# Splitting row maxima by two reductions, and the maxima's unit ahead of the exponentials' in each slot

## The chip, the cores and the metric

One core of one Trainium2 chip runs the kernel. The metric is device time in microseconds (us), the median of several runs. Each core has five engines that work side by side, each through its own queue in order: TensorE (PE in the rows; PEld is its weight load), VectorE (DVE), ScalarE (ACT), GpSimd (POOL) and SyncE (SP), which here issues most DMAs. They wait for one another by semaphores.

## The reference

The input is x of 8 batches, 512 rows and 128 columns, in fp32. One layer is computed: causal attention with 16 heads of 8 columns and rotary embedding, a residual sum and a layer norm, then a linear layer whose input and weights are quantized to a small floating-point grid with a scale per block of 32, again a residual sum and a layer norm.

```
q, k, v = proj(wq, bq), proj(wk, bk), proj(wv, bv)
q, k = rope(q), rope(k)
att = softmax(where(causal, q k^T / sqrt(8), -1e10))
y = (att v) wp^T + bp
x = layernorm(x + y)
out = dequantized(mx_quantize(x)) @ dequantized(mx_quantize(w))^T + bias
x = layernorm(x + out)
```

## The kernel before

**Tiling.** A batch has 16 heads in four groups of four (g), and each group is ten slots of work (k), so that a place is written (g, k). A slot makes one PSUM bank of scores for the row maxima (`score_unit`, L490) and one bank of transposed scores for the exponentials (`softmax_bank`, L522). The maxima run ahead of the exponentials by two groups. Three banks (max_ps) serve the maxima, two (exp_ps) the exponentials, one collects the products with V, and two (misc_ps) go round among all other products of TensorE, in the order of the list `MISC` (L222).

**Maxima.** `row_maxima` (L807) reduces a bank on VectorE with one or two `tensor_reduce` operations into negmax, negated. At slot 9 of a group `split_maxima` (L826) makes two bf16 parts of the 16 maxima of a row: a copy rounded to bf16 (a CAST, L831) and, after a wait, the rest by a subtraction (L833). `turn_max` (L563) transposes the parts on TensorE, `max_rows` (L685) copies them from PSUM on ScalarE, and `send_max_rows` (L320) has SP write them by DMA into two rows of the stacked queries. So the product of softmax_bank already contains the scores less the maximum, and ScalarE only takes the exponential (`exponentials`, L693). GpSimd then zeroes what lies above the diagonal (`mask`, L1045), and `value_part` (L542) multiplies by V at slots 0, 2 and 6.

**Rotation.** For the batch after next, q is projected at (0, 5) and k at (1, 7). `swap` (L667) adds the bias and exchanges the two halves of 64 partitions, by two ScalarE operations. `rotate_cos` (L790) on VectorE, which also frees the misc bank, `rotate_sin` (L433) and `rotate_sum` (L438) on GpSimd follow. The result is cut into three bf16 parts: hi and mid on ScalarE (L677, L681), rest and lo on GpSimd (L444, L449). When lo is done SP writes the parts to DRAM (`write_parts`, L333) and later reads them back in stacked form. The maxima of the next batch's first group are sent behind the writing of the K parts.

**The rest of the layer.** `norm_y` (L835) divides y by the sums on VectorE. The output projection, the residual sum and the statistics follow, `deviation` (L1068) on GpSimd, `shift` (L866) on VectorE, which writes nmr, and `norm` (L706), four ScalarE operations in four slots. The quantization runs in `block_scales`, `over_scales`, `binades`, `magic`, `round_add`, `round_sub`, `lower` and `dequantize`, on VectorE and GpSimd. Norm 1 and the quantization belong to the batch before, norm 2 to the one before that.

**What sets the order.** Each engine's program is written out by hand: a loop over the batches, the groups and the slots. At each slot the engine does its regular work (TensorE in `body`, L611: the exponentials' unit, then the maxima's unit, then the product with V, then the misc work), and what the tables ACT_AT, DVE_AT and POOL_AT (L226 to L235) put there. GpSimd masks at odd slots. VectorE does the maxima first, then the split at slot 9, then norm_y, the cosine products, the residuals and the statistics.

Of the kernel before, what the change touches and what calls it, by code (L numbers as in the profile page):

```python
# [28 lines left out]
BF16 = mybir.dt.bfloat16  # L29
# [5 lines left out]
P = 128  # L35
# [14 lines left out]
def build_layer(nc, x, xT_in, proj_wT, ffn_w, bias_cols, bias_rows, tables, out):  # L50
# [14 lines left out]
    with ExitStack() as ctx:  # L65
        def sb(name, shape, dt=F32):
            return ctx.enter_context(nc.sbuf_tensor(name, shape, dt))
# [4 lines left out]
        def sem(name):  # L72
            return ctx.enter_context(nc.semaphore(name))
# [24 lines left out]
        ks = [sb(f"ks{i}", [P, NP, 2, T], BF16) for i in range(2)]  # L98
        val = [sb(f"val{i}", [P, NT, H, VW]) for i in range(2)]

        negmax = sb("negmax", [P, 2, 2, 2, NT])
        negmax_part = sb("negmax_part", [P, 2, 2, 2, 2, NT], BF16)
        maxrow = sb("maxrow", [32, 2, P], BF16)
        prob = [sb(f"prob{i}", [P, SLOTS, T]) for i in range(2)]
        ones_bf = prob[0][0:2 * NP, 0, 0:T // 2].bitcast(BF16)
# [58 lines left out]

        max_full = sem("max_full")
        max_done = sem("max_done")
        max_hi_done = sem("max_hi_done")
        max_split = sem("max_split")
        exp_full = sem("exp_full")
# [43 lines left out]
        def stacked_before(which, f):  # L213

            if which == 1 or is_at(f, 0, 1):
# [7 lines left out]
                ((1, 1), "y_back"), ((1, 3), "max"), ((1, 5), "project"), ((1, 7), "k"), ((1, 9), "y"),  # L223
                ((2, 4), "max"), ((2, 9), "y"), ((3, 3), "max"), ((3, 8), "xd"), ((3, 9), "y")]

        ACT_AT = {"q_swap": (0, 5), "k_swap": (1, 7), "y_back": (1, 1), "q_hi": (1, 2), "q_mid": (1, 6), "k_hi": (2, 4), "k_mid": (2, 9),  # L226
                  "xd": (3, 8), "norm1": [(2, 0), (2, 1), (2, 2), (2, 3)],
                  "norm2": [(0, 8), (0, 9), (1, 0), (1, 2)]}
        DVE_AT = {"stats2": (0, 2), "moments2": (0, 4), "q_cos": (0, 6), "shift2": (0, 8),
                  "stats1": (1, 6), "moments1": (1, 7), "k_cos": (1, 8), "shift1": (2, 0),  # L230
                  "block_scales": (2, 4), "binades": (2, 6), "magic": (2, 7), "lower": (3, 4)}
        POOL_AT = {"deviation2": (0, 5), "q_sin": (0, 7), "q_sum": (0, 8), "bias1": (1, 2), "q_rest": (1, 4), "q_lo": (1, 9),
                   "deviation1": (1, 8), "k_sin": (2, 0), "k_sum": (2, 1), "over_scales": (2, 4),
                   "k_rest": (2, 6), "k_lo": (3, 2), "add_even": (2, 7), "add_odd": (2, 9), "sub_even": (2, 9),
                   "sub_odd": (2, 9), "dequantize": (3, 4), "bias2": (3, 6)}  # L235

# [4 lines left out]
        def is_at(b, *ns):  # L241
            return b in ns
# [225 lines left out]
        def _(pe):  # L468
# [94 lines left out]
            def turn_max(b, g, use):  # L563

                pe.wait_ge(max_split, NG * b + g + 1)
                use.take(pe)
                nc.tensor.matmul(use.ps[0:32, 0:P],
                                 negmax_part[:, g % 2, :, :, :, :].rearrange("p s a q i -> p (s a q i)"),
                                 ident_bf[:, :], start=True, stop=True).then_inc(use.full, 1)

            def turn_y(b, g, use):
# [39 lines left out]
            def body(b, par):  # L611
                first = is_at(b, 0)
                order = dict(misc_order(b))

                for g in range(NG):
                    for k in range(SLOTS):
                        softmax_bank(b, g, k, par)
                        if g < 2:
                            score_unit(b, g + 2, k, par)
                        elif not is_at(b, B - 1):  # L620
                            score_unit(b + 1, g - 2, k, 1 - par)
                        if k in VALUES_AT and not (first and g == 0):
                            for j in VALUES_AT[k]:
                                if g == 0:
                                    value_part(b - 1, NG - 1, j, 1 - par)
                                else:
                                    value_part(b, g - 1, j, par)
                        what = order.get((g, k))
                        if what == "max":
                            turn_max(*((b, g + 1) if g < NG - 1 else (b + 1, 0)), misc_use(b, what, g))  # L630
                        if what == "y":
                            turn_y(*((b, g - 1) if g > 0 else (b - 1, NG - 1)), misc_use(b, what, g))
                        if what == "v":
                            token_rows(misc_use(b, "v"), xT[1 - par], wT[:, WV, :])
                        if what in ("q", "k"):
                            project_front(b + 2, misc_use(b, what), WQ if what == "q" else WK, par)
                        if what == "weights":
                            turn_weights(misc_use(b, "y_back"))
                        if what == "y_back":
                            turn_y_back(misc_use(b, "y_back"), misc_use(b, "y", 0))  # L640
                        if what == "project":
                            project_out(misc_use(b, "project"), misc_use(b, "y_back"))
                        if what == "xd":
                            turn_xd(b - 1, misc_use(b, "xd"))
                        if what == "linear":
                            linear(misc_use(b, "linear"), misc_use(b - 1, "xd"))
# [15 lines left out]
        def _(act):  # L662
# [1 line left out]
                use.filled(act)  # L664
                nc.scalar.activation(dst, use.ps[:, 0:width], ACT.Copy).then_inc(use.free, 1)  # L665

            def swap(f, use, which):  # L667

                use.filled(act)
                if not is_at(f, 0):  # L670
                    act.wait_ge(parts_out[which], PARTS_OUT[which] * f)
                for to, at in ((0, 64), (64, 0)):
                    last = nc.scalar.activation(rot_b[to:to + 64, which, :], use.ps[at:at + 64, :],  # L673
                                                ACT.Identity, bias=bcol[at:at + 64, which:which + 1])
                last.then_inc(swapped, 1)

            def split_hi(f, which):  # L677
                act.wait_ge(rotated, 2 * f + 1 + which)
# [56 lines left out]
            def body(b, par):  # L735
                order = dict(misc_order(b))
                for g in range(NG):
                    for k in range(SLOTS):
# [6 lines left out]
                        if k == 7 and not (is_at(b, 0) and g == 0):  # L745
                            copy_y(*((b, g - 1) if g > 0 else (b - 1, NG - 1)))
                        if has_front(b):
                            if (g, k) == ACT_AT["q_swap"]:
                                swap(b + 2, misc_use(b, "q"), 0)
                            if (g, k) == ACT_AT["k_swap"]:  # L750
                                swap(b + 2, misc_use(b, "k"), 1)
                            if (g, k) == ACT_AT["q_hi"]:
                                split_hi(b + 2, 0)
                            if (g, k) == ACT_AT["k_hi"]:
# [32 lines left out]
        def _(dve):  # L787
# [19 lines left out]
            def row_maxima(b, g, u):  # L807
                dve.wait_ge(max_full, SLOTS * NG * b + SLOTS * g + u + 1)
                bank, _ = max_bank(g, u)
                nm = negmax[:, g % 2, :, :, :]  # L810

                def reduce(to, scores):
                    return V.tensor_reduce(to, scores, X, ALU.max, negate=True)  # L813

                if u < 4:
                    p, h = u // 2, u % 2
# [9 lines left out]
            def split_maxima(b, g):  # L826

                n = NG * b + g + 1
                dve.wait_ge(max_done, SLOTS * n)
                hi, whole = negmax_part[:, g % 2, :, 0, :, :], negmax[:, g % 2, :, :, :]  # L830
                V.tensor_copy(hi, whole).then_inc(max_hi_done, 1)  # L831
                dve.wait_ge(max_hi_done, n)
                V.tensor_tensor(negmax_part[:, g % 2, :, 1, :, :], whole, hi, ALU.subtract).then_inc(max_split, 1)  # L833

            def norm_y(b, g, use):  # L835

# [93 lines left out]
                step(12, V.tensor_tensor(o, o, spread(scl), ALU.mult))  # L930

            V.memset(ks[0][:, :, 0, :].bitcast(F32), 0.0).then_inc(cleared_stacks, 1)
            dve.wait_ge(first_in, 16 * N_FIRST)
            dve.wait_ge(const_in, 16 * N_CONST)

# [281 lines left out]
```

## Time and profile before

| | |
|---|---|
| runs of the kernel, median (lowest to highest) | 431.32 us (430.35 to 431.39) |
| the profiled execution | 429.75 us |
| its span | 428.0 us |
| busy: TensorE, VectorE, ScalarE, GpSimd | 351.3, 350.4, 269.8, 257.7 us |
| one batch in the middle | 47.81 us |
| VectorE: reductions of the maxima, 448 | 215.8 us |
| VectorE: split of the maxima, 32 | 14.3 + 18.5 us |

The span is what the profile covers, without the start and end of the execution. Busy time is that of executing instructions; matmuls are pipelined, so TensorE's is not its work at its peak. Before about 41 us the kernel loads, projects two batches and computes the first maxima; from there to about 396 us the eight batches run; then the last batch's layer norms and linear layer are done alone.

### The profile page before, as it was taken

How to read it: one execution, taken by the hardware profiler on the slowest of the kernel's cores; microseconds unless marked ns; L12 is line 12 of the kernel's file. 1: busy time of each engine (PE TensorE's matmuls, PEld its weight loads, DVE VectorE, ACT ScalarE, POOL GpSimd, SP SyncE). 2: the span in 40 equal slices, each digit the busy share in tenths (PEclk: the TensorE clock that was granted, in tenths of full speed). 3: DMA queues.
4: the chain of work that ended last, by engine and by line, in shares of the span. 5: the costliest groups of instructions: out<-in, count | busy, mean ns of one | idle time of the engine just before them, and what ended most of it. 6: DMA issues, size and time to landing. Idle time of an engine off the chain costs nothing.

```text
span 428.0 us, 8169 instructions
## 1 busy us (share of the span) xinstructions
PE 351.3 (82%) x2817; PEld 184.0 (43%) x2817; DVE 350.4 (82%) x847; ACT 269.8 (63%) x526; POOL 257.7 (60%) x323
## 2 busy tenths in 40 slices
PE   4437999998979988998979988998979999987502
PEld 2113545553445543453445544453445555532301
DVE  3949998888979899888979898888978999853472
ACT  3420878676757876577757876577747676877121
POOL 7082556365875579466875579476864376539451
PEclk9757999999999999999999999999999999999955
DMA  4394701651047021651049111652046000000000
GB/s 162 104 143 116 110 16 35 134 97 38 2 105 131 6 64 37 124 81 61 4 106 118 18 62 39 130 74 64 2 104 110 27 1 3 28 26 26 0 25 26
DMA packets 27377, 27.41 MB, mean 64 GB/s; under 512 B 4072, under 2 KB 25192, under 8 KB 26664
## 3 DMA queue, kind: packets, MB, share of 16 engines
q1 hardware_dynamic: 25368, 25.31, 28.3%
q10 hardware_dynamic: 1968, 1.58, 1.9%
q8 instruction: 23, 0.38, 0.4%
q14 instruction: 18, 0.15, 0.1%
HBM read 17.96 MB, written 8.39 MB: 62 GB/s over the span
## 4 chain that ended last, share of the span: by engine, by line
PE 47%; DVE 23%; ACT 10%; DMA 7%; POOL 6%; issue 4%; SPq 3%; ACTq 0%; POOLq 0%; DVEq 0%
PE val_ps L557 12%; PE exp_ps L537 12%; DVE negmax L813 9%; PE max_ps L516 9%; PE misc L486 4%; ACT prob L698 4%; DMA qs<-maxrow 4%; PE max_ps L519 3%; ACT rot_b L673 3%; PE misc L479 3%; PE misc L472 3%; ACT x L710 2%; POOL rnd L1088 2%; DVE negmax_part L833 2%; POOL part L451 2%
## 5 line engine op out<-in xcount | busy, mean ns | idle before, releaser
L813 DVE TENSOR_REDUCE negmax<-max_ps 128x1 f32<-128x384 f32 (+2 forms) x448 | 215.8, 528 | 33.6 <-PE max_ps L519 31.9
L698 ACT ACTIVATE prob<-exp_ps 128x512 f32<-128x512 f32 x320 | 183.6, 594 | 69.8 <-PE exp_ps L537 66.7
L1058 POOL TENSOR_SCALAR_AFFINE_SELECT prob<-prob 128x512 f32<-128x512 f32 (+1 forms) x160 | 88.7, 558 | 119.1 <-ACT prob L698 118.4
L537 PE MATMUL exp_ps<-qs,ks 128*128 128x128 bf16 (+3 forms) x512 | 122.6, 302 | 20.0 <-ACT prob L698 13.9
L516 PE MATMUL max_ps<-ks,qs 128*128 128x384 bf16 (+3 forms) x512 | 125.1, 308 | 13.3 <-DMA ks<-k_parts 9.8
L557 PE MATMUL val_ps<-prob,val 128*32 128x512 f32 (+3 forms) x1024 | 88.6, 441 | 1.0 <-POOL prob L1058 1.0
L537 PEld LDWEIGHTS exp_ps<-qs,ks 128*128 128x128 bf16 x512 | 41.0, 97 | 102.9 <-ACT prob L698 73.4
L519 PE MATMUL max_ps<-causal_bf,ident_bf 128*128 128x256 bf16 (+1 forms) x320 | 82.2, 257 | 0.0
L516 PEld LDWEIGHTS max_ps<-ks,qs 128*128 128x128 bf16 x512 | 49.4, 99 | 35.5 <-issue 12.2
L710 ACT ACTIVATE x<-x,nmr,rstd 128x128 f32<-128x128 f32 x60 | 28.7, 487 | 31.2 <-DVE nmr L869 31.2
L519 PEld LDWEIGHTS max_ps<-causal_bf,ident_bf 128*128 128x128 bf16 x320 | 32.0, 100 | 19.9 <-issue 1.4
L557 PEld LDWEIGHTS val_ps<-prob,val 128*32 128x32 f32 x1024 | 22.2, 108 | 24.1 <-issue 21.3
L673 ACT ACTIVATE rot_b<-misc,bcol 64x512 f32<-64x512 f32 x32 | 21.9, 683 | 11.1 <-PE misc L479 7.2
L441 POOL TENSOR_TENSOR rot_a<-rot_a,rot_b 128x512 f32<-128x512 f32 x14 | 17.8, 1270 | 14.7 <-DVE rot_b L436 13.8
L479 PE MATMUL misc<-xT,wT 128*128 128x512 f32 x32 | 19.8, 712 | 8.2 <-DMA wT<-proj_wT 5.2
L1083 POOL TENSOR_TENSOR rnd<-xq,mag 128x512 f32<-128x512 f32 x15 | 19.5, 1301 | 6.8 <-DVE mag L899 5.0
L665 ACT ACTIVATE backT<-misc 128x512 f32<-128x512 f32 x16 | 9.6, 597 | 20.8 <-PE misc L472 20.7
L472 PE MATMUL misc<-tab,rnd 128*128 128x128 f32 x32 | 5.7, 305 | 20.3 <-DVE rnd L464 14.1
L704 ACT ACTIVATE y_raw<-val_ps 128x512 f32<-128x512 f32 x32 | 19.0, 594 | 3.4 <-PE val_ps L557 3.4
L472 PE MATMUL misc<-tab,y_raw 128*128 128x128 f32 x128 | 19.4, 274 | 0.3
L833 DVE TENSOR_TENSOR negmax_part<-negmax,negmax_part 128x16 bf16<-128x16 f32 x32 | 18.5, 579 | 1.1
L1088 POOL TENSOR_TENSOR rnd<-rnd,mag 128x512 f32<-128x512 f32 x15 | 19.1, 1293 | 0.1
(82 smaller groups left out, 378.8 us busy)
## 6 DMA issues: line engine op xcount, KB each, us to landing
ks<-k_parts SPq DMA_DIRECT2D x42, 128.0 KB, 4.9
q_parts<-part SPq DMA_DIRECT2D x24, 128.0 KB, 1.8
k_parts<-part SPq DMA_DIRECT2D x21, 128.0 KB, 1.8
qs<-q_parts SPq DMA_DIRECT2D x14, 192.0 KB
xT<-xT SPq DMA_DIRECT2D x8, 256.0 KB, 3.2
x_res<-x SPq DMA_DIRECT2D x8, 256.0 KB, 4.3
y<-x SPq DMA_DIRECT2D x8, 256.0 KB, 2.4
qs<-q_parts SPq DMA_DIRECT2D x14, 128.0 KB
```

What stands on the lines that cost most here:

```text
L472: last = nc.tensor.transpose(use.ps[:, i * P:(i + 1) * P], src(i), ident)
L479: nc.tensor.matmul(use.ps[:, :], wT[:, w, :], xT[par][:, :], start=True, stop=True)\
L516: nc.tensor.matmul(bank[:, at:at + width], qs[par][:, p, i * P:width], ks[par][:, p, s, 0:width], start=at == 0, stop=False, skip_group_ch ...
L519: nc.tensor.matmul(diagonal, ident_bf[:, :], mask, start=False, stop=True, skip_group_check=True).then_inc(max_full, 1)
L537: last = nc.tensor.matmul(exp_ps[k % 2][:, at:at + T - j * P], ks[par][:, p, s, j * P:(j + 1) * P], qs[par][:, p, j * P:T], start=True, st ...
L557: last = nc.tensor.matmul(val_ps[32 * c:32 * c + VW, j * P:T], val[par][:, j, 4 * g + c, :], pr, start=j == 0, stop=j == 2, skip_group_che ...
L673: last = nc.scalar.activation(rot_b[to:to + 64, which, :], use.ps[at:at + 64, :], ACT.Identity, bias=bcol[at:at + 64, which:which + 1])
L698: nc.scalar.activation(prob[g % 2][:, k, :], exp_ps[k % 2][:, :], ACT.Exp, scale=EXP_SCALE).then_inc(exp_done, 1)
L710: one = nc.scalar.activation(h[:, i, :], h[:, i, :], ACT.Identity, bias=nmr[:, which, i:i + 1], scale=rstd[:, which, i:i + 1])
L813: return V.tensor_reduce(to, scores, X, ALU.max, negate=True)
L1058: G.affine_select(out=at, in_=at, compare_op=ALU.is_ge, fill=0.0, base=0, pattern=pattern, channel_multiplier=-1).then_inc(masked, 1)
L1088: less = G.tensor_tensor(rnd[:, odd, :, :], rnd[:, odd, :, :], mag[:, odd, :, :], ALU.subtract)
```

## The change

Three things are changed. The split of the maxima: row_maxima no longer negates, and writes to every second fp32 element of rowmax, the other being zero from one memset at the start. The first reduction takes the maximum over a single element, read twice through a broadcast, negates, and writes bf16 values: one copy into the upper half of the fp32 beside the maximum, one where turn_max reads it. After a wait the second reduction adds the pair (maximum and negative rounded maximum), negates, and writes the second part as bf16. turn_max reads its 32 columns with a step of four bf16 elements. On TensorE the maxima's unit now stands ahead of the exponentials' unit in every slot. On ScalarE the two halves of each swap are put in two consecutive slots, and the steps behind them on VectorE, ScalarE and GpSimd get later places; the fourth norm2 goes from (1, 2) to (1, 4).

```diff
-        negmax = sb("negmax", [P, 2, 2, 2, NT])
-        negmax_part = sb("negmax_part", [P, 2, 2, 2, 2, NT], BF16)
+        rowmax = sb("rowmax", [P, 2, 2, 2, 2, 2 * NT, 2])
+        rowmax_bf = rowmax[:, :, :, :, :, :, :].bitcast(BF16)
...
-        ACT_AT = {"q_swap": (0, 5), "k_swap": (1, 7), "y_back": (1, 1), "q_hi": (1, 2), "q_mid": (1, 6), "k_hi": (2, 4), "k_mid": (2, 9),
+        ACT_AT = {"q_swap": [(0, 5), (0, 6)], "k_swap": [(1, 8), (1, 9)], "y_back": (1, 1), "q_hi": (1, 2), "q_mid": (1, 6), "k_hi": (2, 5), "k_mid": (2, 9),
                   "xd": (3, 8), "norm1": [(2, 0), (2, 1), (2, 2), (2, 3)],
-                  "norm2": [(0, 8), (0, 9), (1, 0), (1, 2)]}
-        DVE_AT = {"stats2": (0, 2), "moments2": (0, 4), "q_cos": (0, 6), "shift2": (0, 8),
-                  "stats1": (1, 6), "moments1": (1, 7), "k_cos": (1, 8), "shift1": (2, 0),
+                  "norm2": [(0, 8), (0, 9), (1, 0), (1, 4)]}
+        DVE_AT = {"stats2": (0, 2), "moments2": (0, 4), "q_cos": (0, 7), "shift2": (0, 8),
+                  "stats1": (1, 6), "moments1": (1, 7), "k_cos": (2, 0), "shift1": (2, 0),
...
-        POOL_AT = {"deviation2": (0, 5), "q_sin": (0, 7), "q_sum": (0, 8), "bias1": (1, 2), "q_rest": (1, 4), "q_lo": (1, 9),
-                   "deviation1": (1, 8), "k_sin": (2, 0), "k_sum": (2, 1), "over_scales": (2, 4),
+        POOL_AT = {"deviation2": (0, 5), "q_sin": (0, 8), "q_sum": (0, 9), "bias1": (1, 2), "q_rest": (1, 4), "q_lo": (1, 9),
+                   "deviation1": (1, 8), "k_sin": (2, 1), "k_sum": (2, 2), "over_scales": (2, 4),
...
-                                 negmax_part[:, g % 2, :, :, :, :].rearrange("p s a q i -> p (s a q i)"),
+                                 rowmax_bf[:, g % 2, 1, :, :, :, 3].rearrange("p s a m -> p (s a m)"),
...
-                        softmax_bank(b, g, k, par)
                         if g < 2:
                             score_unit(b, g + 2, k, par)
                         elif not is_at(b, B - 1):
                             score_unit(b + 1, g - 2, k, 1 - par)
+                        softmax_bank(b, g, k, par)
...
-                for to, at in ((0, 64), (64, 0)):
+                for h in halves:
+                    to, at = 64 * h, 64 - 64 * h
                     last = nc.scalar.activation(rot_b[to:to + 64, which, :], use.ps[at:at + 64, :],
                                                 ACT.Identity, bias=bcol[at:at + 64, which:which + 1])
-                last.then_inc(swapped, 1)
+                if 1 in halves:
+                    last.then_inc(swapped, 1)
...
+                            for h in range(2):
+                                if (g, k) == ACT_AT["q_swap"][h]:
+                                    swap(b + 2, misc_use(b, "q"), 0, (h,))
+                                if (g, k) == ACT_AT["k_swap"][h]:
+                                    swap(b + 2, misc_use(b, "k"), 1, (h,))
...
-                    return V.tensor_reduce(to, scores, X, ALU.max, negate=True)
+                    return V.tensor_reduce(to, scores, X, ALU.max)
...
+                whole = rowmax[:, g % 2, 0, :, 0, :, :]
+                twice = whole[:, :, :, 0:1].rearrange("p s m (a o) -> p a s m o", a=1)\
+                    .broadcast_to([P, 2, 2, 2 * NT, 1])
                 dve.wait_ge(max_done, SLOTS * n)
-                hi, whole = negmax_part[:, g % 2, :, 0, :, :], negmax[:, g % 2, :, :, :]
-                V.tensor_copy(hi, whole).then_inc(max_hi_done, 1)
+                V.tensor_reduce(rowmax_bf[:, g % 2, :, :, 0, :, 3], twice, X, ALU.max, negate=True)\
+                    .then_inc(max_hi_done, 1)
                 dve.wait_ge(max_hi_done, n)
-                V.tensor_tensor(negmax_part[:, g % 2, :, 1, :, :], whole, hi, ALU.subtract).then_inc(max_split, 1)
+                with nc.allow_low_precision(reason="the middle part of a maximum split in parts"):
+                    V.tensor_reduce(rowmax_bf[:, g % 2, 1, :, 1, :, 3], whole, X, ALU.add, negate=True)\
+                        .then_inc(max_split, 1)
...
+            V.memset(rowmax[:, :, :, :, :, :, :], 0.0).then_inc(rowmax_cleared, 1)
+            dve.wait_ge(rowmax_cleared, 1)
```

## Rows read from the trace of the kernel before

**Rows 1.** The page's first section: busy us (share of span) of each engine, instructions.
```profile
PE 351.3 (82%) x2817; PEld 184.0 (43%) x2817; DVE 350.4 (82%) x847; ACT 269.8 (63%) x526; POOL 257.7 (60%) x323
```

**Rows 2.** Busy time in stretches: us, PE, PEld, DVE, ACT, POOL, PEclk, DMA, GB/s.
```profile
242.98:290.79 47.81, 42.57 (x354) 22.53 (x353) 42.46 (x104) 33.49 (x66) 32.66 (x41) 1.00 0.33 69
...
338.00:378.00 40.00, 39.15 (x344) 20.83 (x346) 37.03 (x100) 28.38 (x58) 22.82 (x33) 1.00 0.06 16
```

**Rows 3.** TensorE's waits, 147.14 to 290.79: total us, times, longest us.
```profile
PE exp_ps L537 <- ACT prob L698: 5.7, 9, 1.1
PE misc L472 <- POOL rnd L464: 3.7, 3, 1.2
PE exp_ps L537 <- DMA qs<-maxrow: 3.4, 4, 0.9
PE misc L472 <- DVE y_tok L842: 1.3, 2, 0.6
...
PEld max_ps L516 <- DVE negmax L813: 4.9, 12, 0.6
```

**Rows 4.** The page's costliest groups, ScalarE: busy us, mean ns | idle before.
```profile
L698 ACT ACTIVATE prob<-exp_ps 128x512 f32<-128x512 f32 x320 | 183.6, 594 | 69.8 <-PE exp_ps L537 66.7
...
L673 ACT ACTIVATE rot_b<-misc,bcol 64x512 f32<-64x512 f32 x32 | 21.9, 683 | 11.1 <-PE misc L479 7.2
```

**Rows 5.** VectorE's groups by form, whole span: busy us, mean ns | idle before.
```profile
L813 DVE TENSOR_REDUCE negmax<-max_ps 128x1 f32<-128x512 f32 x128 | 83.4, 683 | 20.2 <-PE max_ps L519 19.7
...
L813 DVE TENSOR_REDUCE negmax<-max_ps 128x1 f32<-128x128 f32 x128 | 35.8, 280 | 0.0
L833 DVE TENSOR_TENSOR negmax_part<-negmax,negmax_part 128x16 bf16<-128x16 f32 x32 | 18.5, 579 | 1.1
L831 DVE CAST negmax_part<-negmax 128x16 bf16<-128x16 f32 x32 | 14.3, 448 | 1.1
```

**Rows 6.** Durations of two lines, ns: minimum/median/maximum, first and last start.
```profile
L833 DVE TENSOR_TENSOR negmax_part<-negmax,negmax_part x32: 174/549/1103, 35.5 to 378.7; 128x16 bf16<-128x16 f32 x32
...
L881 DVE TENSOR_REDUCE amax<-x x8: 675/677/687, 108.3 to 407.5; 128x16 f32<-128x512 f32 x8
```

**Rows 7.** Timelines of VectorE and GpSimd near 102: start us, us, operation.
```profile
102.65 1.10 DVE L833 TENSOR_TENSOR negmax_part<-negmax,negmax_part 128x16 bf16<-128x16 f32 x1
...
102.56 1.16 POOL L451 TENSOR_TENSOR part<-rot_b,part 128x512 bf16<-128x512 f32 x1
```

**Rows 8.** The chain that ended last, 242 to 249: start us, us, what.
```profile
242.98 0.68 ACT rot_b L673
...
244.39 0.75 DVE rot_a L793
...
246.29 1.09 DVE negmax_part L833
...
248.48 0.14 DVE nmr L869
```

**Rows 9.** Timeline of VectorE after the K projection: start us, us, operation.
```profile
243.52 0.69 DVE L813 TENSOR_REDUCE negmax<-max_ps 128x2 f32<-128x512 f32 x1 [0.32 <-PE max_ps L519]
```

**Rows 10.** ScalarE's waits, 147.14 to 290.79: total us, times, longest us.
```profile
ACT prob L698 <- PE exp_ps L537: 23.0, 31, 1.1
ACT x L710 <- DVE nmr L869: 10.1, 6, 2.5
```

**Rows 11.** The chain that ended last, 263 to 270, across a batch's end.
```profile
263.22 1.57 POOL part L451
...
266.87 1.77 DMA qs<-maxrow
...
269.07 0.22 PE max_ps L516
```

**Rows 12.** The chain that ended last, 281 to 283.
```profile
281.15 0.81 DVE negmax_part L831
...
281.98 0.55 DVE negmax_part L833
```

## What the change will do to the time

> **What bounds the kernel now.** I read the page's busy shares first, then the busy time of whole batches, then the waits of TensorE in the repeating part, then the chain of work that ended last. The page puts TensorE and VectorE level at 82% [rows 1], so neither share decides anything; the stage does. From one K projection to the next is one batch, 47.81 us with 42.57 us of TensorE work [rows 2]. The 5.2 us without TensorE work are what can be won in a batch, unless work itself becomes shorter. The waits over three such batches name where they fall [rows 3]: exponentials' banks that ScalarE has not emptied (5.7 us), the transposes of the dequantized rows (3.7 us), the row maxima that arrive late by DMA (3.4 us), and the transposes that need y_tok (1.3 us). The weight-load row beside them shows something else that is used below: 12 times the maxima's unit stood before a bank that VectorE had not yet emptied, 4.9 us in all.
>
> The chain tells what stands behind these waits. **Stall A**, after the K projection: ScalarE swaps two halves (from 242.98), VectorE does k_cos at 244.39, a maximum, the split with a subtract of 1.09 us, norm_y, a maximum, and only then the shift at 248.48 [rows 8]. ScalarE waits for that shift (nmr) in every batch, 10.1 us in six waits of which each batch has two [rows 10]; its exponentials stand behind it in its queue, and TensorE behind those. **Stall B**, at the end of a batch: GpSimd's long queue ends in k_lo (263.22), SP then writes the K parts, and only behind them sends the next maxima, which land 1.77 us after issue at 268.6 [rows 11]. **Stall C**, in the next group: split 0.81 and 0.55 us [rows 12], then norm_y, while TensorE waits for y_tok.
>
> **The split.** It is a CAST of 448 ns and a subtract of 579 ns in the mean, 32 times [rows 5], for 16 elements per partition. Such a size should be far cheaper: the subtract's shortest is 174 ns, its longest 1103 [rows 6]. The trace shows what stretches it: at 102.65 it lasts 1.10 us, to 103.75, and the GpSimd operation beside it runs from 102.56 to 103.72 [rows 7]; both end together. A VectorE tensor_reduce over SBUF does not do so: the amax reduction, eight times, lasts 675 to 687 ns [rows 6] with the same neighbours.
>
> The new pair are reductions with 32 inputs each. From 128 to 512 inputs a reduction goes from 280 to 683 ns [rows 5], 1.05 ns for each input; extended to 32 inputs that is 280 - 96 x 1.05 = 179 ns. The ends: nothing in the trace reduces so little or writes single bf16 elements eight bytes apart, so I take 0.17 us (the subtract's shortest) and 0.28 us (the 128-input reduction) as bounds, and 0.18 us as nearest. The pair with the wait between costs 0.40 us instead of about 1.06, so 0.66 us less, 21 us of VectorE over 32 splits. Only what lies in a stall counts.
>
> The Trainium skill, VectorE: DVE Perf Modes, section on the perf-mode tier table, speaks against the exchange: a copy of fp32 has a two-per-cycle mode, a reduction never has. By that rule the first step loses at most the price of its extra inputs, about 0.03 us by the slope above, an estimate; the sum would move by 1 us. The Trainium skill, SBUF — State Buffer, section "SBUF: two separate sides", says that a VectorE operation in a two-port mode or with two SBUF inputs and GpSimd exclude each other for a whole instruction; the subtract at 102.65 agrees with its 1.10 us.
>
> **Stall A, worked out.** From the score reduction at 243.52 [rows 9] to the end of the shift at 248.62 VectorE has no gap but 0.17 us. The same work in the new order is: two maxima, split, norm_y, a maximum, k_cos, shift. The split loses 1.09 + 0.45 - 0.40 = 1.15 us. The condition is that the second half of the K swap is done when VectorE comes to k_cos. VectorE needs about 0.65 + 0.65 + 0.40 + 0.5 + 0.65 = 2.85 us first, thus 246.4. ScalarE needs, from the projection's end at 242.95, some 0.55 us until the exponentials' bank is full (two units' matmuls of 0.22 us [rows 11] and the mask), then two exponentials and two halves, 2 x 0.594 + 2 x 0.683 = 2.55 us [rows 4], thus 246.05. It is just enough; the half swap hides behind the maxima, at a margin of 0.3 us. So nmr comes 1.15 us earlier, plus the vanished gap: 1.2 us. Behind it ScalarE alternates normalization and exponential without a gap, so TensorE gets the 1.2 us. k_sin and k_sum move behind GpSimd's mask of (2, 1); k_sum then ends some 1.2 us later against the shifted plan, but k_hi, moved one slot, still finds it done. k_rest comes within 0.3 us of its old place in the plan. SP's order is untouched.
>
> **Stall B.** GpSimd's queue from the first rounding add to k_lo has no gap and starts on VectorE's magic numbers, which hang on norm1. It moves up by the same 1.2 us, so A's gain survives here, and stall B stays. The exchange of maxima's unit and exponentials' gives one thing more: at (0, 0) TensorE can do the maxima's unit while the rows are in flight. A unit of 0.22 us [rows 11] and its shorter mask, 0.3 us, fit in the 0.85 us of each such wait [rows 3]: 0.3 us per batch. Elsewhere the exchange moves TensorE's work against no wait, but it makes ScalarE's banks fill one unit later; I take nothing there, and the bad end is the last rival.
>
> **Stall C.** The split at 281.15 falls from 1.36 to 0.40 us [rows 12]. Against it q_cos, moved a slot later, now lies before set_values, and the half swaps, q_sin and q_sum are later; VectorE filled its old place while waiting, so about 0.25 us is lost. The fourth norm2 moves from (1, 2) to (1, 4), which frees ScalarE for 0.4 us before q_hi. TensorE's wait of about 0.65 us (1.3 us in two) [rows 3] goes, but ScalarE's norm2 keeps its place after shift2: 0.5 us, between 0 and 0.65.
>
> **The rest.** The memset of 256 elements and its wait stand before the first loads have landed: nothing; uncovered it would cost 0.3 to 0.7 us once, between the 128- and 512-input reductions. The transposition of the parts now loads 32 columns eight bytes apart. No row shows such a load; between nothing and one more score matmul step of 0.22 us, 32 times, up to 7 us. I take nothing, as only 32 columns are loaded.
>
> **The sum.** 1.2 + 0.3 + 0.5 = 2.0 us in each of the five batches that have all three stalls (1 to 5), 10 us. Batches 0, 6 and 7 have little to give: the stretch from 338 to 378 has 39.15 us of TensorE work in 40.00 [rows 2]. I give them 1 us together. The span goes from 428.0 to 417.0 us, the profiled execution from 429.75 to 418.75. The median of the runs is 431.32, 1.57 above that execution; taking the same 11 us from it gives 420.3 us.
>
> **Rivals.** (1) *Stall B swallows A.* If GpSimd's queue, now with k_sin and k_sum behind a mask, is late by itself, the 1.2 us of A return as a longer wait for the maxima. Then 0.3 + 0.5 remain, five times, 4 us: 427.3 us. For it: the queue has no gap before k_lo. Against it: its start hangs on VectorE's numbers, and k_rest is moved by only 0.3 us. Chance 0.17.
>
> (2) *The change does not do what it says:* the reductions wait for GpSimd like the old pair. The stalls stay, and only the exchange's 0.3 us and some of C remain, 2 us: 429.3 us. The even length of the amax rows speaks against it. Chance 0.07.
>
> (3) *Score-first starves ScalarE,* the slower one. Today a maxima's unit that waits for its bank has the exponentials' unit already behind it; changed, the exponentials' unit waits too. Such waits are 4.9 us in three batches, 1.6 us a batch at four places [rows 3], to which four units of 0.3 us are added, 2.8 us a batch. If ScalarE or its followers end last at all of them, six batches lose 17 us against 11 won: 437 us. It decides from the point where ScalarE has no slack there. Against it stand 23.0 us in 31 waits of ScalarE for TensorE in three batches [rows 10], slack of 0.7 us each, and a faster split that shortens the bank waits. Chance 0.12.
>
> **How the numbers follow.** The forecast has 0.64. A measurement can tell about 0.3% here, 1.3 us. Faster by more than that: 0.64 + 0.15 of (1) + 0.03 of (2) = 0.82. The same: 0.02 + 0.04 = 0.06. Slower: (3), 0.12. The best case has 1.5 us in A, the whole 0.85 in B and 0.65 in C, 15 us, with 2.3 us in the others: 414 us, and 413 with a split at its lower bound. Upwards the range takes in (1), (2) and a load that costs something: 429.5. Left out are (3) and the tails, 0.2.
>
> **What would show it.** Right, if both split reductions last 0.17 to 0.20 us with no long ones, whatever GpSimd does; if ScalarE's waits for nmr shrink by over a microsecond in stall A; if TensorE's waits for y_tok are gone; if the wait for the maxima at (0, 0) is shorter and has a maxima's unit ahead of it; and if a batch is about 45.8 us. Wrong, if the reductions vary up to a microsecond (2), if the waits for maxima or dequantized rows grow (1), if ScalarE's waits for TensorE grow at the places where VectorE holds the banks (3), or if k_cos waits long for the second half.

## The result and the profile after

The changed kernel takes 417.47 us (median, 416.85 to 418.27), the kernel before 430.99 us beside it: a ratio of 0.9689, 95% interval 0.9666 to 0.9711, 13.4 us less. The forecast was 420.3 us, in a range of 413.0 to 429.5. The profiled execution took 418.27 us with a span of 415.8, so 12.2 us of span are gone. Runs more than 1.5% above the fastest of the same kernel count as slow and are left out of every ratio; below this concerns only the run with the dequantization ahead of k_lo.

The split first. These are VectorE's groups by form in the changed kernel (busy us, mean ns | idle before), and the durations of the two lines in ns (minimum/median/maximum), to be held against [rows 5] and [rows 6]:

```profile
L838 DVE TENSOR_REDUCE rowmax<-rowmax 128x32 bf16<-128x32 f32 x32 | 7.2, 225 | 1.1
L842 DVE TENSOR_REDUCE rowmax<-rowmax 128x16 bf16<-128x32 f32 x32 | 6.2, 194 | 1.1
...
L838 DVE TENSOR_REDUCE rowmax<-rowmax x32: 220/224/230, 36.0 to 366.4; 128x32 bf16<-128x32 f32 x32
L842 DVE TENSOR_REDUCE rowmax<-rowmax x32: 191/194/197, 36.3 to 366.7; 128x16 bf16<-128x32 f32 x32
```

Thirty-two of each, and not one is stretched: 21 of the 64 lie wholly inside a 512-element GpSimd operation, and they last no longer than the others. Then a batch, and the waits in three batches, changed kernel (143.59 to 279.71), for TensorE and ScalarE, to be held against [rows 2], [rows 3] and [rows 10]:

```profile
234.33:279.71 45.38, 42.56 (x355) 22.65 (x354) 39.62 (x103) 33.96 (x66) 32.61 (x40) 1.00 0.34 72
...
PE misc L473 <- POOL rnd L465: 3.0, 3, 1.0
PE max_ps L517 <- DVE rowmax L818: 2.1, 6, 0.4
PE exp_ps L538 <- DMA qs<-maxrow: 1.6, 3, 0.6
PE exp_ps L538 <- ACT prob L702: 0.2, 1, 0.2
...
PEld max_ps L517 <- DVE rowmax L818: 17.7, 27, 1.2
...
ACT prob L702 <- PE exp_ps L538: 25.0, 36, 1.3
ACT x L714 <- DVE nmr L879: 3.9, 6, 0.7
```

A batch takes 45.38 us instead of 47.81, with the same 42.56 us of TensorE work. The wait for exponentials' banks fell from 5.7 to 0.2 us, that for y_tok is no longer among TensorE's waits, ScalarE's wait for nmr fell from 10.1 to 3.9, and the longest from 2.5 to 0.7. In stall A the chain that ended last now reads so (start us, us, what), where [rows 8] had the subtract with 1.09 us and k_cos ahead of it:

```profile
237.04 0.23 DVE rowmax L838
...
237.30 0.20 DVE rowmax L842
...
238.59 0.75 DVE rot_a L798
239.34 0.44 DVE nmr L879
```

TensorE's work is the same in both kernels, so landmarks in it can be compared. These are the starts of the K projection and of the four transpositions of maxima, as differences in us, in one middle batch of each kernel; S, O and H are the runs below with the split alone, the order alone and the half swaps alone. The other middle batches agree with these within 0.05 us, but for one each in before, S, O and H, which is 0.2 to 0.6 us longer: there TensorE waits for the maxima's DMA at (1, 0), in the row of stall C.

| stretch | before | S | O | H | all three |
|---|---|---|---|---|---|
| K projection to (2, 4): stall A | 9.29 | 8.05 | 9.21 | 7.72 | 7.70 |
| (2, 4) to (3, 3) | 9.51 | 9.23 | 9.86 | 9.52 | 9.76 |
| (3, 3) to (0, 3): stall B | 12.96 | 13.26 | 12.40 | 12.94 | 12.69 |
| (0, 3) to (1, 3): stall C | 11.86 | 11.03 | 11.96 | 11.01 | 11.07 |
| (1, 3) to the K projection | 4.20 | 4.43 | 4.14 | 4.20 | 4.16 |
| batch | 47.82 | 46.00 | 47.57 | 45.39 | 45.38 |

Stall A gave 1.59 us, stall C 0.79, stall B 0.27, and 0.25 us were lost between A and B. The columns S and H already show what the prediction did not see.

### The profile page after: what moved, and what is told of

It reads as the page before. It is cut to its first block, busy times and chain, and to the rows that moved or that the text cites. A ratio compares the mean times of both kernels' runs of the same rounds, so it can differ in the third digit from the quotient of the medians.

```text
span 415.8 us, 8171 instructions
## 1 busy us (share of the span) xinstructions
PE 352.5 (85%) x2817; PEld 185.4 (45%) x2817; DVE 332.5 (80%) x848; ACT 271.9 (65%) x526; POOL 257.4 (62%) x323
## 4 chain that ended last, share of the span: by engine, by line
PE 48%; DVE 23%; ACT 8%; DMA 7%; POOL 7%; SPq 3%; issue 3%; ACTq 1%; POOLq 0%; DVEq 0%
PE val_ps L558 12%; PE max_ps L517 11%; DVE rowmax L818 10%; PE exp_ps L538 10%; PE misc L487 5%; ACT prob L702 4%; PE max_ps L520 4%; DMA qs<-maxrow 3%; PE misc L473 3%; ACT x L714 3%; POOL rnd L1100 3%; PE misc L480 2%; POOL part L452 2%; DMA fw<-ffn_w 2%; DMA ks<-k_parts 2%
## 5 line engine op out<-in xcount | busy, mean ns | idle before, releaser
L818 DVE TENSOR_REDUCE rowmax<-max_ps 128x1 f32<-128x384 f32 (+2 forms) x448 | 214.4, 528 | 33.3 <-PE max_ps L520 30.9
L702 ACT ACTIVATE prob<-exp_ps 128x512 f32<-128x512 f32 x320 | 186.2, 595 | 76.9 <-PE exp_ps L538 74.0
L517 PEld LDWEIGHTS max_ps<-ks,qs 128*128 128x128 bf16 x512 | 44.2, 99 | 94.6 <-issue 45.2
L538 PEld LDWEIGHTS exp_ps<-qs,ks 128*128 128x128 bf16 x512 | 46.3, 98 | 38.4 <-ACT prob L702 16.9
L473 PE MATMUL misc<-tab,y_raw 128*128 128x128 f32 x128 | 20.4, 283 | 1.2
L452 POOL TENSOR_TENSOR part<-rot_b,part 128x512 bf16<-128x512 f32 x14 | 18.3, 1308 | 0.0
```

The source lines that it names most:

```text
L452: eng.tensor_tensor(part[:, which, 2, :], rot_b[:, which, :], part[:, which, 1, :], ALU.subtract).then_inc(lo_done, 1)
L473: last = nc.tensor.transpose(use.ps[:, i * P:(i + 1) * P], src(i), ident)
L517: nc.tensor.matmul(bank[:, at:at + width], qs[par][:, p, i * P:width], ks[par][:, p, s, 0:width], start=at == 0, stop=False, skip_group_ch ...
L538: last = nc.tensor.matmul(exp_ps[k % 2][:, at:at + T - j * P], ks[par][:, p, s, j * P:(j + 1) * P], qs[par][:, p, j * P:T], start=True, st ...
L702: nc.scalar.activation(prob[g % 2][:, k, :], exp_ps[k % 2][:, :], ACT.Exp, scale=EXP_SCALE).then_inc(exp_done, 1)
L818: return V.tensor_reduce(to, scores, X, ALU.max)
```

## The experiments

The edits are shown shortened; what does not matter for the point is left out of a line.

**The split alone.**

```
-  V.tensor_copy(hi, whole)
-  V.tensor_tensor(part[1], whole, hi, subtract)
+  V.tensor_reduce(parts[0], twice, max, negate)
+  V.tensor_reduce(parts[1], whole, add, negate)
```

> The kernel before with the split by two reductions alone; order of units and swaps as before. Theory (the split carries the gain): in stall A the shift's chain loses 1.54 - 0.42 = 1.1 us, in stall C TensorE's wait of 0.6 us for y_tok goes; about 1.7 us in each of batches 1 to 5 and 1 us in the others, 9 to 10 us in all: 421 to 422 us. K's cosine product still comes before the split, so nothing else moves. Rival (the parts work only together, because the shift stays behind the long K swap): the gain in A stays under 0.5 us a batch, and the time is 426 us or more. Rival 2 (GpSimd's queue takes the gain back at the batch's end): waits for the maxima grow by a microsecond a batch, 426 to 427 us.

Measured: 421.84 us, 0.9782 of before (0.9762 to 0.9802), 9.4 us less by the ratio. The theory held: the table has 1.24 us in stall A and 0.83 in C, of which 0.23 are lost again before the next K projection. In stall A the two reductions lie inside the GpSimd mask beside which the old CAST lasted 0.49 us. Timelines of VectorE and GpSimd in this run (start us, us):

```profile
240.58 0.23 DVE L834 TENSOR_REDUCE rowmax<-rowmax 128x32 bf16<-128x32 f32 x1
240.84 0.20 DVE L838 TENSOR_REDUCE rowmax<-rowmax 128x16 bf16<-128x32 f32 x1
...
240.41 0.64 POOL L1066 TENSOR_SCALAR_AFFINE_SELECT prob<-prob 128x512 f32<-128x512 f32 x1 [1.00 <-ACT prob L699]
```

Of all 64 reductions of the split here, 41 lie wholly inside a 512-element GpSimd operation, and the longest lasts 0.23 us.

**The order alone.**

```
-  softmax_bank(b, g, k, par)
   score_unit(...)
+  softmax_bank(b, g, k, par)
```

> The kernel before with the maxima's unit ahead of the exponentials' alone. Theory: only the wait for the maxima at the head of a batch is covered, 0.3 us in each of five batches, and the wait of 0.6 us at the group after the K swap; 428.5 to 430 us. Rival (the order starves ScalarE where VectorE holds the banks): slower than before, 433 us or more, with ScalarE's waits for the exponentials' banks well over the 23 us in three batches of before. Rival 2 (the order is what brings most of the gain): 424 us or less.

Measured: 430.09 us, 0.9971 (0.9957 to 0.9984), 1.3 us less. It wins 0.56 us a batch in stall B, where a maxima's unit now runs during the wait, and loses 0.35 between (2, 4) and (3, 3), where VectorE lags and the exponentials' unit waits behind the maxima's. The first rival is real but small; ScalarE's waits for TensorE rose to 26.9 us, and the time did not.

**The half swaps alone**, with their tables.

```
-  "q_swap": (0, 5), "k_swap": (1, 7), ... "q_cos": (0, 6), "k_cos": (1, 8)
+  "q_swap": [(0, 5), (0, 6)], "k_swap": [(1, 8), (1, 9)], ... "q_cos": (0, 7), "k_cos": (2, 0)
```

> The kernel before with the swaps in two slots each, and the tables that go with them, alone; old split, old order. Theory: the K cosine product moves behind the split, the sum on VectorE's path to the shift stays, only its wait of 0.17 us goes; in stall C the cosine product is put into the path to the shift, 0.3 us lost. No change within 1.5 us: 430 to 432 us. Rival (the long swap on ScalarE is itself a large part of stall A): 427 us or less. Rival 2 (the later rotation is late for GpSimd's queue): 434 us or more.

Measured: 420.40 us, 0.9749 (0.9729 to 0.9768), 10.8 us less. My theory, no change, fell. The first rival's time came, 427 us or less, but not its reason, as will be seen. The old split is still in this kernel, and the trace shows what became of it. Timelines of VectorE, then of GpSimd, in stall A of this run (start us, us), and the durations of the two old lines:

```profile
238.17 0.18 DVE L835 CAST negmax_part<-negmax 128x16 bf16<-128x16 f32 x1
238.38 0.17 DVE L837 TENSOR_TENSOR negmax_part<-negmax,negmax_part 128x16 bf16<-128x16 f32 x1
...
238.57 0.64 POOL L1062 TENSOR_SCALAR_AFFINE_SELECT prob<-prob 128x512 f32<-128x512 f32 x1 [0.65 <-ACT prob L701]
239.18 1.16 POOL L451 TENSOR_TENSOR part<-rot_b,part 128x512 bf16<-128x512 f32 x1
...
L837 DVE TENSOR_TENSOR negmax_part<-negmax,negmax_part x32: 174/178/1217, 36.2 to 368.1; 128x16 bf16<-128x16 f32 x32
...
L835 DVE CAST negmax_part<-negmax x32: 174/176/1268, 35.9 to 367.9; 128x16 bf16<-128x16 f32 x32
```

With k_cos moved behind it, the split stands at 238.17 to 238.55, ahead of GpSimd's mask at 238.57. In the kernel before, ScalarE's long swap and k_cos put it beside that mask and q_lo, as in [rows 7]. In the batch of [rows 8], where the subtract of 1.09 us follows at 246.29, the timelines of VectorE and GpSimd read so:

```profile
245.77 0.49 DVE L831 CAST negmax_part<-negmax 128x16 bf16<-128x16 f32 x1
...
245.60 0.63 POOL L1058 TENSOR_SCALAR_AFFINE_SELECT prob<-prob 128x512 f32<-128x512 f32 x1 [1.01 <-ACT prob L698]
246.20 1.16 POOL L451 TENSOR_TENSOR part<-rot_b,part 128x512 bf16<-128x512 f32 x1
```

The median of the subtract fell from 549 to 178 ns without a change to the operation. The same happens in stall C, where the split now falls into a gap between q_sin, which ends at 272.40, and the mask, which starts at 273.58. So the split and the half swaps take away the same collision, one by an operation that does not care for GpSimd, the other by moving the old one out of its way. That is why both columns, S and H, win nearly the same in A and C.

The rival's reason, the long swap on ScalarE itself, is out for stall A. From the start of the K projection to the end of the shift it is 6.71 us before (241.91 to 248.62), 5.47 with the split alone, which keeps the long swap, and 5.14 here. From there to (2, 4) it is 2.58 us in all three. So the stall hangs on VectorE's way to the shift: on it the split takes 0.39 us instead of 1.61, and the swap's own part is the wait of 0.17 us ahead of k_cos, which is gone.

**Split and order**, swaps as before.

```
   "k_swap": (1, 7), "k_cos": (1, 8)   # as before
+  two reductions; score_unit ahead of softmax_bank
```

> Split and order changed, swaps and tables as before. Theory (parts add up): the split's 9 to 10 us and the order's 1.5 to 2 us, 419 to 420.5 us, so the swaps are worth 2 to 3 us in the whole change. Rival (the swaps carry nothing): the same as the changed kernel, 417 to 418 us. Rival 2 (order and swaps belong together): the order loses without them, 423 us or more.

Measured: 418.72 us, 0.9713 (0.9694 to 0.9731), 12.4 us less, somewhat more than the 10.7 of its two parts and just below the expected range. What the swaps add to it, 0.4 to 1.0 us by the ratios of the changed kernel, is nearer to the first rival's nothing than to the 2 to 3 us of the theory.

**Split and swaps**, order as before.

```
-  score_unit(...); softmax_bank(...)
+  softmax_bank(...); score_unit(...)
```

> Split and swaps changed, order of the units as before. Theory: what is missing against the changed kernel is the order's worth, 0.3 us a batch at the head of a batch and a little at the group after the K swap; 419 to 420 us. Rival (the order is worth nothing): 417 to 418 us, with the wait for the maxima at the head of a batch as short as in the changed kernel. Rival 2 (order and swaps belong together): 422 us or more.

Measured: 418.77 us, 0.9724 (0.9705 to 0.9744), 11.9 us less. In three batches TensorE's waits for the maxima were 3.2 us in four waits, against 1.6 in three in the changed kernel: the order's part, as expected, and worth 0.9 to 1.5 us by the ratios.

**Order and swaps**, the old split.

```
-  V.tensor_reduce(...); V.tensor_reduce(...)
+  V.tensor_copy(hi, whole); V.tensor_tensor(part[1], whole, hi, subtract)
```

> Order and swaps changed, the split by copy and subtract as before. Theory: without the shorter split stalls A and C stay, only the head of a batch is won; 427 to 430 us, and the split's two operations again vary between 0.17 and about 1.2 us with GpSimd's operations beside them. Rival (order and swaps bring most of the gain, the split little): 421 us or less.

Measured: 419.14 us, 0.9729 (0.9708 to 0.9750), 11.7 us less. The theory missed by 8 us or more, for the reason found in the half swaps alone; the rival named the result. The gains of the parts are 9.4, 1.3 and 10.8 us, 21.5 us added up; the whole is 13.4. Split and swaps alone would add to 20.2, and give 11.9 together, so some 8 us are one and the same stall, won twice. In a middle batch the reductions win nothing on top of order and swaps: from one K projection to the next it is 45.29 to 45.34 us here, with the old split, and 45.36 to 45.38 in the changed kernel. A part of what is left between the two runs lies between the K projections at 58.12 and 99.02, where a subtract of 1.21 us still makes TensorE wait 0.7 us for y_tok.

**q_lo one slot earlier.** In the changed kernel the shift of stall A is itself stretched. Timelines of VectorE and GpSimd there:

```profile
239.26 0.51 DVE L879 SCALAR_TENSOR_TENSOR nmr<-mv,rstd 128x4 f32<-128x4 f32 x1
...
238.59 1.16 POOL L452 TENSOR_TENSOR part<-rot_b,part 128x512 bf16<-128x512 f32 x1
```

The shift ends at 239.77, q_lo at 239.75. The edit to the changed kernel:

```
-  "q_lo": (1, 9)
+  "q_lo": (1, 8)
```

> The changed kernel with GpSimd's last Q part (q_lo) moved one slot forward, from (1, 9) to (1, 8), so that it runs ahead of the mask of (1, 9). In the changed kernel the shift behind the K cosine product lasts 0.51 us at 239.26 and ends with q_lo (238.59 to 239.75). Theory (the shift, with two SBUF inputs, waits for GpSimd's operation): it lasts about 0.18 us, and stall A loses 0.3 us in each of five batches; 415.5 to 416.5 us. Rival (the shift's length has another cause, or what is won is taken back by GpSimd's queue at the end of the batch): 417 to 418 us.

Measured: 415.85 us, 0.9653 (0.9637 to 0.9669), against 0.9689 and 0.9704 for the changed kernel in two other groups of runs: 1.6 to 2.2 us less. The shift has become short (timeline of VectorE in this run):

```profile
238.83 0.15 DVE L879 SCALAR_TENSOR_TENSOR nmr<-mv,rstd 128x4 f32<-128x4 f32 x1
```

**q_lo earlier, with the old split.** Order and swaps changed, copy and subtract, and the same move.

```
-  V.tensor_reduce(...); V.tensor_reduce(...);   "q_lo": (1, 9)
+  V.tensor_copy(...); V.tensor_tensor(...);     "q_lo": (1, 8)
```

> Order and swaps changed, the split by copy and subtract as before, and q_lo one slot earlier on GpSimd, as in the run e7_lo_early. There GpSimd is busy without a gap from about 1.9 us before the split to 1.2 us after its start, so the old split must collide again in stall A. Theory (the moved swaps won their time by taking the old split out of GpSimd's way, the reductions by not caring): the copy or the subtract in stall A lasts 0.6 to 1 us again, and the time is 420 to 423 us, slower than the same without the move (419.1), although the move made the changed kernel faster by 1.6. Rival (the swaps won by ScalarE's order, the split's length plays no part): the move is worth the same as in the changed kernel, 417 to 418 us.

Measured: 416.84 us, 0.9677 (0.9656 to 0.9699), 2.2 us less by the ratio than without the move. The theory missed and the rival's time came, but the run says nothing for the rival's reason: the collision that I wanted to provoke did not happen. VectorE and GpSimd in stall A of this run:

```profile
236.46 0.17 DVE L835 CAST negmax_part<-negmax 128x16 bf16<-128x16 f32 x1
236.67 0.18 DVE L837 TENSOR_TENSOR negmax_part<-negmax,negmax_part 128x16 bf16<-128x16 f32 x1
...
236.40 0.20 POOL L1074 TENSOR_TENSOR vpe<-mv,eps 128x4 f32<-128x4 f32 x1
236.68 1.06 POOL L1076 TENSOR_TENSOR rstd<-vpe,half 128x4 f32<-128x4 f32 x1
```

GpSimd is busy all the time, but with operations on four elements. The subtract and the power start together, so this pair decides little. Later in the same run a CAST lies wholly inside a power that is already running, and takes its shortest time:

```profile
325.25 0.17 DVE L835 CAST negmax_part<-negmax 128x16 bf16<-128x16 f32 x1
...
324.56 1.02 POOL L1076 TENSOR_TENSOR rstd<-vpe,half 128x4 f32<-128x4 f32 x1
```

So it is not GpSimd's being busy that stretches the split, but its 512-element operations. A run in which the moved-out old split is pushed back into one of these was not made.

**The changed kernel again**, as the base of the next two.

```
   (no edit)
```

> The changed kernel once more, beside the others of this call: 417 to 418 us, the base for the next two.

Measured: 417.27 us, 0.9704 (0.9681 to 0.9727).

**Maxima ahead of the K parts.** q_lo early, and in SP's program:

```
-  write_parts(sp, b + 2, 1)
   send_max_rows(sp, b + 1, 0, ...)
+  write_parts(sp, b + 2, 1)
```

> The run e7_lo_early with SP sending the maxima of the next batch's first group ahead of writing the K parts, instead of behind. Theory of stall B (the maxima are copied at 252.4 and wait only in SP's queue behind k_lo, until 257.3): TensorE's wait at the head of a batch, 0.5 us in each of five batches, goes; 412.5 to 414 us. Rival (the K parts written later delay the next stacking, or the next wait ends just as late): 415.5 to 416.5 us, no gain.

Measured: 413.88 us, 0.9617 (0.9592 to 0.9643). TensorE's waits for the maxima in three batches fell from 1.7 to 0.4 us. The reading of stall B, that the maxima stood behind k_lo in SP's queue, holds.

**Dequantization ahead of k_lo**, on top of that.

```
-  "k_lo": (3, 2)
+  "k_lo": (3, 5)
```

> The run e10_maxima_first with k_lo moved on GpSimd from (3, 2) to (3, 5), behind the dequantization. Theory (TensorE's other wait of stall B, 1.0 us for the dequantized rows in each of five batches, is k_lo's 1.6 us ahead of them in GpSimd's queue): that wait goes, 4 to 5 us less than e10_maxima_first: 408 to 410 us. Rival (the dequantization then waits for VectorE's lower step, or the K parts are late for the stacking): 411 us or more.

Measured: 433.24 us, from 427.21 to 437.87 in 12 runs; 0.9998 (0.9965 to 1.0031). The theory missed by more than 20 us. In the traced run, one of 435.09 us, the wait for the dequantized rows is gone, but a new one has come at (1, 0), for the maxima, 9.4 us in three batches. SP's timeline, the chain that ended last, and stretches behind it (us, PE, PEld, DVE, ACT, POOL, PEclk, DMA, GB/s):

```profile
224.78 1.30 SPq L342 DMA_DIRECT2D k_parts<-part  x3
226.12 0.45 SPq L319 DMA_DIRECT2D xT<-xT  x1
226.66 2.20 SPq L371 DMA_DIRECT2D qs<-q_parts  x6
228.90 1.33 SPq L362 DMA_DIRECT2D qs<-ks  x2
230.31 1.29 SPq L326 DMA_DIRECT2D qs<-maxrow  x2
...
230.98 8.87 DMA qs<-maxrow
...
240.00:241.00 1.00, 1.00 (x9) 0.16 (x8) 0.00 (x0) 0.68 (x2) 0.00 (x0) 0.78 1.19 127
241.00:242.00 1.00, 1.00 (x7) 0.13 (x2) 0.00 (x0) 0.30 (x1) 0.00 (x0) 0.50 1.00 97
...
244.00:245.00 1.00, 1.00 (x11) 0.26 (x9) 0.69 (x1) 0.97 (x3) 1.00 (x2) 1.00 0.16 32
```

The later k_lo pushes the K parts to 224.78, and with them the Q stacking, directly ahead of the next maxima. These land 8.87 us after issue instead of 1.77 [rows 11]. TensorE stands for 3.5 us, and behind that its granted clock falls to 0.50 (1.2 GHz) by 241, and is back at 1.00 at 244.

**K parts later still**, behind the maxima of group 1:

```
   send_max_rows(sp, b, 1, ...)
   load_residual(sp, b - 1)
+  write_parts(sp, b + 1, 1)
   stack(sp, b + 1, 1 - par, 1)
...
-  write_parts(sp, b + 2, 1)
```

> The run e11_dequantize_first with SP writing the K parts later still: behind the maxima of the next batch's group 1, just before they are read back, instead of ahead of the Q stacking and these maxima. In e11 TensorE waited 3 us in each batch at (1, 0), for maxima that landed late behind the K parts and the two stackings on the DMA queue. Theory (k_lo behind the dequantization is sound, only SP's order spoiled it): the wait for the maxima at (1, 0) goes, and so does the 1.0 us for the dequantized rows; 408 to 411 us. Rival (the DMA engines themselves are full at that place, or the K stacking is then late for the maxima's unit of the next batch): 416 us or more.

Measured: 406.14 us (405.15 to 407.12), 0.9423 (0.9399 to 0.9448), the fastest of all, and 2 us below the expected range. The same transfers in another order, then, cost nothing that TensorE waits for. The waits of TensorE in three batches (140 to 272) are down to one row, and both waits of stall B are gone:

```profile
PE max_ps L517 <- DVE rowmax L818: 2.1, 6, 0.4
```

A batch takes 43.17 us (from the K projection at 184.87 to the next at 228.04), close to the 42.09 us of TensorE's work in it.

## Why the prediction came out right, and where it did not

**What bounds the kernel** held. No engine's share decided; the stalls did, in the places named, and TensorE's work in a batch stayed at 42.56 us.

**The split** was taken at 0.18 us for each operation. It took 0.225 and 0.194, inside the bounds of 0.17 and 0.28, though the first is above the 0.20 named as a sign of being right. That they do not care for GpSimd held, for the 21 here and the 41 in the split alone that lie inside a 512-element operation, so rival (2) is out. But the row that I took this from could not show it. The amax reductions do not have "the same neighbours": beside seven of the eight GpSimd does nothing (around the one at 251.97 it stands still from 251.90 to 253.23), and beside the one at 383.02 a mask runs for its first 0.1 us. As far as that row goes, the conclusion came true by luck.

**Stall A** was forecast at 1.2 us and gave 1.59. (1.15 us and the gap of 0.17 are 1.32; the sum went on with 1.2.) VectorE came to k_cos at 238.57 and the second half swap ended just before 238.59, so the margin of 0.3 us was used up, and nothing more. From the start of the K projection to the end of the shift it is 5.44 us instead of 6.71: 1.27 us, the size forecast. In this the shift is stretched by q_lo to 0.51 us, a new wait that the sum had not; q_lo early took it away. The other 0.32 us come behind the shift: from its end to (2, 4) it is 2.58 us in the four runs with the old order of the units, and 2.25 or 2.26 in all with the new one. There the prediction had taken nothing for the exchange, and most of it is lost again on the way to (3, 3).

**The cause put behind stall A's gain** was only half of it, and this is the step that failed: "the same work in the new order ... the split loses 1.09 + 0.45 - 0.40" took the old split's length as a property of the operation at any place, and the half swaps as a mere condition. The run with the half swaps alone has the old split at 0.18 and 0.17 us there. The moved k_cos lets VectorE reach the split 0.9 us sooner behind the K projection (2.9 us after its start instead of 3.9), ahead of GpSimd's mask. I had the row that says so, the two operations that end together [rows 7], and did not ask what the new places do to that meeting. The sum was right all the same, since it compares the old way to the shift with the new one as a whole, and a stall can be won only once: split and swaps each win it, and the combination gives it once. What fell is what the gain was credited to: on top of order and swaps the reductions win nothing in a middle batch.

**Stall B** was forecast at 0.3 us for the exchange, and gave 0.27 from (3, 3) to (0, 3). The order alone gives 0.56 there; the split hands 0.30 back that it wins between (2, 4) and (3, 3) (columns O and S). Against it stand 0.25 us lost from (2, 4) to (3, 3), taken as nothing in the sum. There, rival (3) is at work on a small scale: the bank waits in front of the maxima's unit rose from 4.9 to 17.7 us in three batches. TensorE itself waited 2.1 us there instead of 0.9, and ScalarE's waits rose from 23.0 to 25.0, not to the 2.8 us a batch that the rival priced. Rival (1), GpSimd's queue late by itself, did not come: with split and swaps alone, where no unit is put ahead, the waits for the maxima were 3.2 us, not more than the 3.4 before, and A's gain stayed.

**Stall C** was forecast at 0.5 us and gave 0.79. That is above the bound of 0.65, which was only TensorE's wait for y_tok; what stands behind that wait moved up too. The run with the split alone wins 0.83 there without any of the moves (0.60 with the row behind it), the run with the half swaps alone 0.85: here too one stall, won by either. Where the last 0.15 us above the bound come from was not tried.

**The rest**: the memset took 272 ns at 3.1, under the first loads. The strided weight load is 106 ns, and its matmul 243; the loads before had 92 and 229. That is 14 ns in 32 places, 0.4 us, at the good end of the bounds. The sum of 11 us stands against 12.2 us of span and 13.4 of medians; the four whole stretches from one K projection to the next (98.27 to 289.73 before, 98.23 to 279.71 changed) gave not 2.0 but 2.5 us each, 10.0 in all, and everything else 2.2 us where the sum had 3.

**The Trainium skill**, SBUF — State Buffer, section "SBUF: two separate sides", gave the reason for the split's length, an exclusive port for a VectorE operation with two SBUF inputs or in a two-port mode beside a GpSimd operation. The subtract (end 103.75, GpSimd's operation 103.72), the CAST of stall C (281.95, against 281.92) and the shift (239.77, against 239.75) agree. It also says that GpSimd holds the port for its whole instruction; the run with the old split and q_lo early differs, with 0.17 us for a CAST wholly inside a GpSimd power of 1.02 us (324.56 to 325.58), so here the measurement decides.

## What to carry to other kernels

An operation that is long beside another engine's work can be made short in two ways, by another form or by another place, and the gains do not add; look for the meeting in the trace before crediting either. When steps are moved, check which operations they will newly stand beside, as the shift beside q_lo showed. A short DMA that the next stage waits for should be sent ahead of long ones in its queue and not directly behind them.

## What the runs showed of the hardware

A tensor_reduce over 32 SBUF elements took 194 ns with 16 outputs and 225 ns with 32. That would be about 2 ns for an output, an estimate from these two alone; they also differ in what they compute and in how they read, so the price is not shown by itself. A 512-element GpSimd operation that is already running stretches a small VectorE CAST, subtract or shift until its end; a four-element power of 1.02 us did not stretch a CAST of 0.17 us inside it. After TensorE had stood for 3.5 us its granted clock was 0.50 (1.2 GHz) for about three microseconds, with TensorE at work, and then 1.00 again.
